# A four-layer graph kernel: the first sweep's degrees through memory, and the end of layer 0 recut

## The chip, the cores and the metric

One core of one Trainium2 chip. The metric is the device time of one execution in microseconds (us); smaller is better. All data is fp32.

## The reference

x is 4096 x 128, adj is 4096 x 4096 and symmetric in its pattern only. Four layers, each added to x, each on a normalised copy of x:

```
h = max(layernorm(x), 0);  d = rsqrt(rowsum(adj) + 1e-6)
x += relu(batchnorm( (d[:,None] * adj * d[None,:]) @ (h @ W0 + b0) ))         # layer 0
h = max(layernorm(x), 0);  x1 = silu((adj @ h) @ W1 + b1)
x += silu((adj @ x1) @ W1 + b1)                                               # layer 1, a and b
h = max(layernorm(x), 0);  S = where(adj < 0.5 and off the diagonal, exp(-(1/adj - 1/mu)^2 / (2 sigma^2)), 0)
x += S @ (h @ W2 + B2)                                                        # layer 2
h = max(layernorm(x), 0);  a = adj + I;  d3 = rsqrt(rowsum(a))
x += (d3[:,None] * a * d3[None,:]) @ (h @ W3) + b3                            # layer 3
```

The batch norm of layer 0 needs the mean and variance of every column over all 4096 rows, so nothing of layer 1 can start before the last row of layer 0.

## The kernel before

The adjacency lies in memory as 8 x 8 tiles of 512 x 512 (1 MB), too much to keep, so each layer reads it again. A *product* is one tile times one *panel* (512 rows) of a layer's operand: four matmuls of 128 x 128 by 128 x 512, eight instructions in the profile, added up in a PSUM bank per row of tiles. There are 64 products for each of five passes (layer 1 has two). Tiles go through nine slots (`tiles`), and up to layer 1 a tenth, the third slot of `weights`. Eight PSUM banks are split into three "main", two "chain" and three "small".

A planner (`Planner`, L133) writes one list of steps, and each engine walks that list and issues its own part, in that order, with semaphores between engines. SyncE issues all tile loads in one queue (L634 to L649), each behind the step that frees its slot. A *visit* is one tile's stay in a slot.

The first sweep (`rows` in `sweeps`, L94) visits all 64 tiles by rows. VectorE adds the eight tiles of a row (`row_add`, L887 to L902), then folds the four blocks of the sum to two and to one (L900, L901). TensorE's `fold` (L1118) sums over the columns; VectorE copies the sums (L906, L907); POOL takes the power -1/2 (L683), multiplies the panel's support by it to make layer 0's operand (L689), and makes a diagonal matrix (L694), with which TensorE spreads the degrees over all partitions (`degree_row`, L1124). Only then can a product with that panel be made. The input side of a panel is `norm` (VectorE and POOL, L673 and L677), `scale` (ScalarE, L759), `transpose` (L1100), a bias matmul (L1054, from a bias that VectorE splits into three bf16 parts) and `support` (L1110).

In this sweep the products on and below the diagonal and three above it are made, 39 in all, as soon as planner ticks and holds (`STAGES`, `SUPPORTS_AT`, `HOLD`, `LONG_HOLD`) let them; ScalarE takes each row's sum out of its bank (`chain_evacuate`, L738). The second sweep (L95) makes the other 25 by rows; VectorE adds each row's two parts (L924), multiplies by the degree row (L929) and takes batch-norm statistics (L930). Then `batch_norm` (L931), and for each panel `bn_apply` (ScalarE, L766), `untranspose` (L1094), the addition to x (L968), `norm` and `scale`, of which layer 1's operand is made.

Of the kernel before, what the change touches and what calls it, by code (L numbers as in the profile page):

```python
# [40 lines left out]
MAIN_BANKS, CHAIN_BANKS, SMALL_BANKS = 3, 2, 3  # L41
IN, L0, L1A, L1B, L2, L3 = "input", 0, 1, 2, 3, 4
# [5 lines left out]
SUPPORTS_AT = (0, 0, 11, 12, 25, 34, 39, 46)  # L48
BIAS_PARTS = 3
# [11 lines left out]
LONG_HOLD = 16  # L61
X_REST_AT = 11


def kept_in_dram(i, j):

    return KEPT[i][j] == "x"


def early_layer0(i, j):  # L70
# [6 lines left out]
    IN: [(0, "norm"), (1, "scale"), (3, "transpose"), (4, "support")],  # L77
    "degree": [(0, "fold"), (5, "degree_row")],
# [7 lines left out]
MAKES = {("degree", "fold"): (L0, 3), ("batch_norm", "scale"): (L1A, 2), (L1A, "dense"): (L1B, 2),  # L86
# [3 lines left out]
def sweeps():  # L90
# [3 lines left out]
    rows = [(i, j, False, j <= i or early_layer0(i, j)) for i in up for j in fresh_last(i, range(NP - 1, i, -1)) + [i]]  # L94
# [13 lines left out]
class Step:  # L108


    def __init__(self, kind, layer=None, i=0, j=0, visit=None, k=None, e=None, bank=None, bank_uses=0, bank_free=None,
                 first=False, last=False, operand=None, products=0, ready=None, stages=None,
                 norm=None, ev=None, ev_free=0, rows=None, rows_free=0, ht=None, ht_free=0, ht_e=None,
                 support=None, diag_free=0, acc_free=0, chain_count=0, main_count=0, n=None):
# [13 lines left out]
        self.diag_free, self.acc_free = diag_free, acc_free  # L128
        self.chain_count, self.main_count = chain_count, main_count
        self.n = n  # L130


class Planner:  # L133
    def __init__(self):
# [8 lines left out]
        self.summing_rows = False  # L143
# [20 lines left out]
    def stage(self, panel):  # L164
# [19 lines left out]
        elif what == "untranspose":  # L184
            panel.e = self.small("untranspose", layer=layer, i=i, ev=panel.ev, ready=panel.ready).e
# [5 lines left out]
        elif what == "norm":  # L191
# [5 lines left out]
            if layer in ("batch_norm", L2):  # L197
                s.e = panel.e
            if layer == L1B:
                s.silu, s.biased = panel.silu, panel.biased  # L200
                self.silu_norms[s.silu] = s.norm
# [20 lines left out]
        elif what == "fold":  # L222
            self.made["fold", i] = self.small("fold", i=i, support=self.made["support", i],
                                              diag_free=self.made.get(("degree_row", i - 1), -1) + 1).e
            made_by = ("pool", i)
        elif what == "degree_row":
            panel.e = self.small("degree_row", i=i).e
            self.made["degree_row", i] = panel.e
# [9 lines left out]

    def run_due(self):
# [6 lines left out]
        kept = [t for t in self.late if t[0] <= len(self.visits) - (LONG_HOLD if t[3] > t[2] and t[1] == L0 else HOLD)]  # L246
# [14 lines left out]
    def product(self, v, layer, i, j, kind):  # L261
# [25 lines left out]
        if kind == "chain":  # L287
# [3 lines left out]
            if (layer, i) == (L0, NP - 1):  # L291
                self.take_until(self.made, ("degree_row", i))

                self.emit("layer0_evacuate", i=i, chain_count=n + 1, e=self.made["degree_row", i])
        elif layer == L0:
            self.take_until(self.made, ("degree_row", i))
            self.emit("layer0_evacuate", i=i, bank=g.bank, k=k, chain_count=self.made["partial", layer, i],
                      e=self.made["degree_row", i])
# [74 lines left out]
    def tile_loads(self):  # L373
# [4 lines left out]
        for t, s in enumerate(self.steps):  # L378
# [4 lines left out]
            if s.kind == "product":  # L383
                v.k = s.k + 1
            elif s.kind == "row_add":

                v.added = s.visit + (1 if s.n else 2)
                if s.n == 1:
                    last[s.visit - 1] = t
            elif s.kind == "radial_mask":  # L390
                v.radial = s.ready[1]
# [26 lines left out]
    def run(self):  # L418
        all_sweeps = sweeps()
        for main, chain, tiles in all_sweeps:  # L420
            for i, _, m, ch in tiles:
                for key, on in ((("main", main, i), m), (("chain", chain, i), ch)):
                    self.size[key] = self.size.get(key, 0) + on
        for n, (main, chain, tiles) in enumerate(all_sweeps):
            if main == L1A:
                self.layer0_visits = len(self.visits)
            if chain == L0:
                for i in range(NP):

                    self.begin(IN, i, SUPPORTS_AT[i])  # L430
# [7 lines left out]
            self.summing_rows = chain == L0  # L438
            self.run_due()
            for i, j, m, ch in tiles:  # L440
                if (main, i, j) == (L0, 2, NP - 1):

                    self.emit("layer3_degrees", e=self.made["fold", NP - 1])
                v = len(self.visits)
                self.visits.append(Step("visit", i=i, j=j))
                if chain == L0:
                    self.emit("row_add", visit=v, i=i, n=v % NP, last=v % NP == NP - 1,
                              acc_free=self.made.get(("fold", i - 2), -1) + 1)
                    if j == i:
                        self.begin("degree", i, self.tick)  # L450
                if m:
                    self.product(v, main, i, j, "main")
                if ch:
                    if self.due.get((chain, j), 1 << 30) <= self.tick and not self.summing_rows:
# [3 lines left out]
                if chain == L0:  # L458
                    self.tick += 1
# [9 lines left out]
def graph_layers_kernel(nc, x_in, adj_in, w0, b0, gamma, beta, w1, b1, w2, b2, mu, sigma, w3, b3, out):  # L469
# [5 lines left out]
    with ExitStack() as ctx:  # L475
# [7 lines left out]
        kept = nc.dram_tensor("kept_weights", [NP, NP, P, B, PANEL], fp32, kind="Internal").ap()  # L483
        tiles = sb("tiles", [P, TILE_SLOTS, B, PANEL])
# [14 lines left out]
        diag = sb("diag", [P, B, P])  # L499
        w_sb = sb("w_sb", [P, 4, P])  # L500
        biases = sb("biases", [BIAS_PARTS, 2, P])
        bias_rows = sb("bias_rows", [P, 2, P])
        bias_rest = sb("bias_rest", [BIAS_PARTS, P])
        bias_sum = sb("bias_sum", [BIAS_PARTS, P])
        bias_part = ctx.enter_context(nc.sbuf_tensor("bias_part", [BIAS_PARTS, P], bf16))
        bias_parts = ctx.enter_context(nc.sbuf_tensor("bias_parts", [BIAS_PARTS, P], bf16))
        bf16_ones = ctx.enter_context(nc.sbuf_tensor("bf16_ones", [BIAS_PARTS, P], bf16))
# [15 lines left out]
        ln_var = sb("ln_var", [P, 2, B])  # L523
        ln_negmean = sb("ln_negmean", [P, 2, B])
# [640 lines left out]
```

## Time and profile before

| | |
|---|---|
| median of 3 runs | 1258.23 us (1257.52 to 1261.98) |
| profiled execution | 1261.74 us |
| its span, first to last instruction | 1259.8 us |
| TensorE busy | 1190.9 us (95%), granted clock 0.986 |
| VectorE, ScalarE, POOL busy | 750.7, 617.5, 145.1 us |
| first product of layer 0 starts | 39.73 us |
| last of layer 0's sums is read from | 313.45 us |
| first product of layer 1 starts | 325.09 us |

A row of a timeline has the start, the time from the first to the last of the instructions merged into it, the engine, the line, and in brackets how long the engine was idle before and what ended that. A product of eight instructions at full speed is 3.43 us.

### The profile page before, as it was taken

Reading aid. Unit: us, or ns where it says so; the run is one execution under the profiler, and the core shown is the slowest. Engines: PE = TensorE matmul, PEld = TensorE weight load, DVE = VectorE, ACT = ScalarE, POOL = GpSimd, SP = SyncE. Lnnn points to the kernel's source line nnn. Section 1 sums busy time; section 2 is a strip of 40 time slices with the busy share of each in tenths; the row PEclk is TensorE's granted clock in tenths of the full one; section 3 lists DMA queues with packets and bytes.
Section 4 is the critical chain, followed back from the end, with each engine's and each line's share of the span. In section 5 each row is a group of like instructions: output and inputs, shape, how many; then the busy total and the mean of one; then the engine's idle time right before and its main releaser. Section 6 shows DMA issues by size and latency. Waiting matters only on the chain.

```text
span 1259.8 us, 8811 instructions
## 1 busy us (share of the span) xinstructions
PE 1190.9 (95%) x3100; PEld 556.2 (44%) x3100; DVE 750.7 (60%) x822; ACT 617.5 (49%) x437; POOL 145.1 (12%) x92
## 2 busy tenths in 40 slices
PE   2789999999799999999999999999999999999998
PEld 1434444444344444444445444444444444444444
DVE  7789766112685765666647567777467666741123
ACT  2113000000788887797765778887527485810000
POOL 2464222010330000000001000000110000000000
PEclk9899999999799999999999999999999999999999
DMA  9999887887289779486699545554765755648871
GB/s 364 422 366 366 335 319 276 293 305 268 95 304 398 301 296 346 159 316 253 275 390 367 209 158 180 187 193 174 277 228 229 300 209 225 218 171 303 305 272 33
DMA packets 51226, 336.51 MB, mean 267 GB/s; under 512 B 5610, under 2 KB 10480, under 8 KB 10608
## 3 DMA queue, kind: packets, MB, share of 16 engines
q1 hardware_dynamic: 41616, 303.06, 64.0%
q10 hardware_dynamic: 9568, 32.91, 6.5%
q8 instruction: 25, 0.41, 0.1%
q14 instruction: 17, 0.14, 0.0%
HBM read 303.44 MB, written 32.51 MB: 267 GB/s over the span
## 4 chain that ended last, share of the span: by engine, by line
PE 83%; DVE 6%; issue 4%; POOL 3%; ACT 2%; DMA 2%; SPq 0%; DVEq 0%; ACTq 0%; POOLq 0%
PE main L1080 52%; PE chain L1080 27%; PE small L1087 2%; DMA tiles<-in_adj_dram 2%; DVE weights L1018 1%; DVE recips L1020 1%; POOL d L683 1%; PE small L1110 1%; DVE weights L1025 1%; POOL ln_rstd L673 1%; DVE recips L896 1%; POOL operand_b L689 1%; ACT recips L795 1%; PE small L1094 1%; ACT recips L796 1%
## 5 line engine op out<-in xcount | busy, mean ns | idle before, releaser
L1080 PE MATMUL main<-tiles,operand_b 128*128 128x512 f32 x792 | 348.2, 594 | 1.1 <-POOL operand_b L689 1.1
L1080 PE MATMUL chain<-tiles,operand_b 128*128 128x512 f32 x688 | 315.7, 605 | 16.6 <-POOL operand_b L689 16.6
L1080 PE MATMUL main<-tiles,operand_a 128*128 128x512 f32 x512 | 227.6, 597 | 3.5 <-issue 3.5
L1080 PEld LDWEIGHTS main<-tiles,operand_b 128*128 128x128 f32 x792 | 148.8, 191 | 178.9 <-issue 178.9
L1080 PEld LDWEIGHTS chain<-tiles,operand_b 128*128 128x128 f32 x688 | 132.5, 194 | 183.3 <-issue 183.3
L1018 DVE TENSOR_TENSOR weights<-tiles,recips 128x2048 f32<-128x2048 f32 x64 | 147.0, 2297 | 89.9 <-ACT recips L796 73.1
L1025 DVE SCALAR_TENSOR_TENSOR weights<-tiles,recips 128x2048 f32<-128x2048 f32 x64 | 148.0, 2313 | 72.5 <-ACT recips L805 72.5
L804 ACT ACTIVATE recips<-recips,radial 128x2048 f32<-128x2048 f32 x64 | 127.9, 1999 | 80.3 <-DVE recips L1020 75.7
L1080 PEld LDWEIGHTS main<-tiles,operand_a 128*128 128x128 f32 x512 | 97.1, 192 | 121.5 <-issue 121.5
L1020 DVE SCALAR_TENSOR_TENSOR recips<-weights,recips 128x2048 f32<-128x2048 f32 x64 | 146.7, 2292 | 2.2
L795 ACT ACTIVATE recips<-tiles,tiny 128x2048 f32<-128x2048 f32 x64 | 127.6, 1993 | 34.3 <-DVE weights L1025 33.4
L1080 PE MATMUL main<-weights,operand_a 128*128 128x512 f32 x288 | 128.4, 592 | 0.8 <-issue 0.8
L805 ACT ACTIVATE recips<-recips,radial 128x2048 f32<-128x2048 f32 x64 | 128.2, 2003 | 2.1
L796 ACT ACTIVATE recips<-recips 128x2048 f32<-128x2048 f32 x64 | 122.3, 1910 | 2.0
L896 DVE TENSOR_TENSOR recips<-recips,tiles 128x2048 f32<-128x2048 f32 x44 | 104.7, 2380 | 5.3 <-DMA tiles<-in_adj_dram 1.8
L738 ACT ACTIVATE partial<-chain 128x512 f32<-128x512 f32 x28 | 16.5, 588 | 178.4 <-PE chain L1080 178.4
L1080 PE MATMUL chain<-weights,operand_a 128*128 128x512 f32 x224 | 100.5, 593 | 1.9 <-DVE weights L1025 1.9
L673 POOL TENSOR_TENSOR ln_rstd<-ln_var,minus_half 128x4 f32<-128x4 f32 x32 | 56.0, 1751 | 393.3 <-DVE ln_var L845 355.5
L1080 PEld LDWEIGHTS main<-weights,operand_a 128*128 128x128 f32 x288 | 54.1, 190 | 66.0 <-issue 66.0
L1080 PEld LDWEIGHTS chain<-weights,operand_a 128*128 128x128 f32 x224 | 42.2, 190 | 54.0 <-issue 51.2
L957 DVE TENSOR_TENSOR sums_t<-main,partial 128x512 f32<-128x512 f32 x21 | 14.5, 688 | 75.3 <-PE main L1080 75.3
L708 POOL TENSOR_SCALAR_AFFINE_SELECT weights<-weights 128x2048 f32<-128x2048 f32 x8 | 15.3, 1916 | 376.0 <-DVE weights L1025 376.0
(102 smaller groups left out, 583.0 us busy)
## 6 DMA issues: line engine op xcount, KB each, us to landing
tiles<-in_adj_dram SPq DMA_DIRECT2D x249, 1024.0 KB, 5.6
kept_weights<-weights ACTq DMA_DIRECT2D x29, 1024.0 KB, 7.6
weights<-kept_weights SPq DMA_DIRECT2D x29, 1024.0 KB, 4.8
weights<-in_adj_dram SPq DMA_DIRECT2D x9, 1024.0 KB, 6.5
out_dram<-scratch ACTq DMA_DIRECT2D x8, 256.0 KB, 2.3
x<-in_x_dram SPq DMA_DIRECT2D x1, 1536.0 KB, 24.1
x<-in_x_dram SPq DMA_DIRECT2D x1, 512.0 KB, 5.1
w_sb<-in_L_gnn_W_dram ACTq DMA_DIRECT2D x3, 64.0 KB
```

Source lines behind the costliest of these rows:

```text
L673: nc.gpsimd.tensor_tensor(ln_rstd[:, h, :], ln_var[:, h, :], minus_half[:, 0:B], ALU.pow)\
L738: nc.scalar.activation(partial[:, s.i, :], banks[s.bank][:, :], ACT.Copy)\
L795: then(nc.scalar.activation(y, tile_of(s.visit), ACT.Ln, bias=tiny[:, 0:1]))
L796: nc.scalar.activation(y, y, ACT.Exp, scale=-1.0).then_inc(recip_seeded, 1)
L804: then(nc.scalar.activation(y, y, ACT.Square, bias=radial[:, 2:3]))
L805: nc.scalar.activation(y, y, ACT.Exp, scale=radial[:, 4:5]).then_inc(exp_done, 1)
L896: nc.vector.tensor_tensor(acc, acc, tile, ALU.add).then_inc(rows_added, 1)
L1018: then(nc.vector.tensor_tensor(t, tile_of(s.visit), y, ALU.mult))
L1020: nc.vector.scalar_tensor_tensor(out=flat(y), in0=flat(t), scalar=2.0, in1=flat(y), op0=ALU.subtract, op1=ALU.mult).then_inc(recip_done, 1)
L1025: nc.vector.scalar_tensor_tensor(out=weights[:, s.n % S_SLOTS, :, :], in0=tile_of(s.visit), scalar=CUTOFF, in1=recips[:, s.m % Y_SLOTS, :, ...
L1080: last = nc.tensor.matmul(bank[:, :], operand_of[s.layer][:, B * s.j + b, :], moving[:, b, :], start=s.first and b == 0, stop=s.last and b ...
L1087: last = nc.tensor.matmul(small[s.bank][:, b * P:b * P + P], sums_t[:, s.ev % 2, b * P:b * P + P], w_sb[:, 3 if s.layer == L3 else 1, :], ...
```

## The change

The first sweep is no longer written by ticks: a new function gives each row of tiles a fixed list of orders, dealt out behind its eight visits. Row i issues product (i,0), then (i-1,i-1), then an early product, then (i,1) to (i,i-1); the input of panel i+1 is made in the same row. Row 1 visits its tile (1,0) first.

```diff
+FIRST_ROW = ("norm 0 norm 1", "scale 0 transpose 0", "scale 1 support 0", "transpose 1 support 1", "", "", "", "")
+INPUT_ORDERS = {0: ("norm",), 4: ("scale", "transpose"), 5: ("support",)}
+    def first_sweep(self, rows):
...
+                todo = [f"product {i} 0", f"product {i - 1} {i - 1}"][::1 if i > 1 else -1]
+                todo += [f"product {i - 2} {i - 1}"] if i >= 2 and early_layer0(i - 2, i - 1) else []
+                todo += [f"product {i} {j}" for j in range(1, i)]
...
+                s = self.emit("row_add", visit=v, i=i, n=n, last=n == NP - 1)
...
+                if n == NP - 1:
+                    self.emit("fold", i=i)
+                    self.emit("degrees", i=i)
+                run(orders[n])
```

The fold writes into a bank of its own use (`row_sums` in main bank 1). ScalarE, not VectorE, reads it, and scales the operand block by block behind POOL's power; a product waits for each block by itself. The bias is added by POOL behind the support, and the bias matmul, its splitting, the diagonal and the degree rows by matmul go.

```diff
+                elif s.kind == "degrees":
+                    act.wait_ge(folds_done, s.i + 1)
+                    nc.scalar.activation(deg_in[:, blocks], row_sums[:, blocks], ACT.Copy, bias=DEG_EPS)
+                    nc.scalar.activation(row_sum[:, blocks], row_sums[:, blocks], ACT.Copy).then_inc(sums_read, 1)
+                    act.wait_ge(support0_biased, s.i + 1)
+                    act.wait_ge(degree_ready, s.i + 1)
+                    for n in range(B * s.i, B * s.i + B):
+                        nc.scalar.activation(operand_of[L0][:, n, :], support0[:, n, :], ACT.Copy, scale=d0[:, n:n + 1])\
+                            .then_inc(operand0_ready, 1)
```

VectorE folds the sum of the first seven tiles to two blocks before the eighth, and adds the eighth in two halves; the eighth tiles of rows 0 to 2 are loaded in two halves, and x in four pairs of panels (at the start and behind visits 7, 15 and 31) instead of two parts. The small layer-norm buffers get eight slots instead of two.

Product (7,7) moves behind product (0,4) of the second sweep. There the degrees of all rows are transposed (`degree_rows`), written to memory, and read back spread over all partitions, for which VectorE's first evacuation waits.

```diff
+                elif s.kind == "degree_rows":
+                    nc.scalar.activation(degree_line, small[s.bank][0:NBLK, 0:P], ACT.Copy)\
                         .then_inc(small_taken[s.bank], 1)
+                    wait_taken(act, s.e)
+                    act.dma_start(degrees[:, :], degree_line).then_inc(degrees_stored, 16)
+                elif s.kind == "degree_rows_load":
+                    act.wait_ge(degrees_stored, 16)
+                    act.dma_start(degree_rows.rearrange("p i n -> p (i n)"),
+                                  degrees.rearrange("(a n) p -> a (n p)", a=1).broadcast_to([P, N]))\
+                        .then_inc(degree_rows_loaded, 16)
```

Row 6 keeps its chain bank to the last product (6,7): one VectorE instruction multiplies the bank by the degree row. Batch norm multiplies mean and gamma while POOL makes the power. Panel 0 of layer 1 goes through apply, untranspose, addition, norm and scale in two halves of two blocks, and the first product waits for blocks 0 and 1 singly and for blocks 2 and 3 together.

```diff
+                    if s.held:
+                        dve.wait_ge(degree_rows_loaded, 16)
+                        dve.wait_ge(products_done, s.k + 1)
+                        nc.vector.tensor_tensor(part, banks[s.bank][:, :], degree_rows[:, s.i, :], ALU.mult)\
+                            .then_inc(chain_taken, 1)
...
+                        if by_half and b < HALF:
+                            pe.wait_ge(first_scaled, b + 1)
+                        elif by_half and b == HALF:
+                            wait_operand(s.operand)
```

## Rows read from the trace of the kernel before

**Rows 1.** The page: the span in 40 equal slices, busy tenths.

```profile
PE   2789999999799999999999999999999999999998
```

**Rows 2.** By stage: window, length, busy of PE, PEld, DVE, ACT, POOL; clock; DMA.

```profile
45.00:60.00 15.00, 12.11 (x45) 7.83 (x44) 10.92 (x8) 4.51 (x9) 1.98 (x2) 0.77 1.02 423
...
165.00:180.00 15.00, 14.63 (x30) 6.38 (x31) 14.11 (x7) 1.19 (x2) 3.27 (x2) 0.89 0.72 267
...
225.00:313.30 88.30, 88.30 (x207) 38.79 (x205) 14.49 (x24) 1.19 (x2) 7.00 (x3) 1.00 0.80 288
```

**Rows 3.** The chain of waits in order of time: start, us, what.

```profile
237.81 75.55 PE main L1080 x176
```

**Rows 4.** Timeline of PE in the first sweep.

```profile
39.73 5.20 PE L1080 MATMUL chain<-tiles,operand_b 128*128 128x512 f32 x8 [5.90 <-POOL operand_b L689]
...
88.65 3.67 PE L1080 MATMUL chain<-tiles,operand_b 128*128 128x512 f32 x8 [1.09 <-POOL operand_b L689]
...
123.90 0.60 PE L1100 MATMUL small<-ident,rows 128*128 128x128 f32 x4
124.34 1.02 PE L1124 MATMUL small<-diag,ones 128*128 128x512 f32 x2
...
125.61 1.16 PE L1110 MATMUL small<-w_sb,rows_t 128*128 128x128 f32 x8
126.61 7.03 PE L1080 MATMUL chain<-tiles,operand_b 128*128 128x512 f32 x16
...
133.47 0.95 PE L1118 MATMUL small<-ones,recips 128*128 128x1 f32 x8
134.28 3.68 PE L1080 MATMUL chain<-tiles,operand_b 128*128 128x512 f32 x8
140.38 7.11 PE L1080 MATMUL chain<-tiles,operand_b 128*128 128x512 f32 x16 [2.41 <-POOL operand_b L689]
...
165.37 8.80 PE L1080 MATMUL chain<-tiles,operand_b 128*128 128x512 f32 x16 [2.41 <-POOL operand_b L689]
```

**Rows 5.** Timeline of DVE: the ends of rows 0, 5 and 7.

```profile
27.56 2.29 DVE L896 TENSOR_TENSOR recips<-recips,tiles 128x2048 f32<-128x2048 f32 x1 [0.34 <-DMA tiles<-in_adj_dram]
29.89 1.23 DVE L900 TENSOR_TENSOR recips<-recips 128x1024 f32<-128x1024 f32 x1
31.14 0.69 DVE L901 TENSOR_TENSOR recips<-recips 128x512 f32<-128x512 f32 x1
...
189.59 0.16 DVE L906 COPY row_sum<-small 128x4 f32<-128x4 f32 x1 [9.99 <-PE small L1118]
...
209.03 0.69 DVE L901 TENSOR_TENSOR recips<-recips 128x512 f32<-128x512 f32 x1
```

**Rows 6.** Timeline of POOL: the power of a row's degrees, twice.

```profile
134.77 3.03 POOL L683 TENSOR_TENSOR d<-deg_in,minus_half 128x4 f32<-128x4 f32 x1 [15.72 <-DVE deg_in L907]
...
223.46 1.01 POOL L683 TENSOR_TENSOR d<-deg_in,minus_half 128x4 f32<-128x4 f32 x1 [25.06 <-DVE deg_in L907]
```

**Rows 7.** Timeline of all engines from layer 0's last sum to layer 1's first product.

```profile
313.45 0.69 DVE L924 TENSOR_TENSOR partial<-main,partial 128x512 f32<-128x512 f32 x1 [1.29 <-PE main L1080]
...
316.27 0.55 POOL L702 TENSOR_TENSOR bn_rstd<-bn_var,minus_half 128x1 f32<-128x1 f32 x1 [42.72 <-DVE bn_var L934]
...
317.43 1.52 ACT L766 ACTIVATE sums_t<-partial,bn_affine 128x512 f32<-128x512 f32 x2 [78.99 <-DVE bn_affine L940]
...
322.01 1.02 POOL L673 TENSOR_TENSOR ln_rstd<-ln_var,minus_half 128x4 f32<-128x4 f32 x1 [5.19 <-DVE ln_var L842]
...
323.34 1.65 ACT L759 ACTIVATE operand_a<-x,ln_shift,ln_rstd 128x128 f32<-128x128 f32 x4 [2.96 <-POOL ln_shift L677]
...
325.09 5.88 PE L1080 MATMUL main<-tiles,operand_a 128*128 128x512 f32 x8 [3.47 <-issue]
```

**Rows 8.** The page: DMA issues, count, KB each, median us from issue to landing.

```profile
kept_weights<-weights ACTq DMA_DIRECT2D x29, 1024.0 KB, 7.6
...
x<-in_x_dram SPq DMA_DIRECT2D x1, 1536.0 KB, 24.1
```

More of the change, by code:

```diff
@@ L76 @@
 STAGES = {
-    IN: [(0, "norm"), (1, "scale"), (3, "transpose"), (4, "support")],
-    "degree": [(0, "fold"), (5, "degree_row")],
+    IN: [(0, "norm"), (0, "scale"), (0, "transpose"), (0, "support")],
     "batch_norm": [(0, "bn_apply"), (2, "untranspose"), (2, "norm"), (3, "scale")],
@@ L198, in stage @@
                 s.e = panel.e
+            if layer == "batch_norm" and i == 0:
+                s.e_first = panel.e_first
             if layer == L1B:
@@ L245, in run_due @@
         ready = [t for t in self.late if self.due.get((t[1], t[3]), 1 << 30) <= self.tick]
-        kept = [t for t in self.late if t[0] <= len(self.visits) - (LONG_HOLD if t[3] > t[2] and t[1] == L0 else HOLD)]
+        kept = [t for t in self.late if t[0] <= len(self.visits) - (HOLD)]
         if kept or ready:
@@ L385, in tile_loads @@
             elif s.kind == "row_add":
-                v.added = s.visit + (1 if s.n else 2)
+                v.added = s.adds + (s.n == 0)
                 if s.n == 1:
-                    last[s.visit - 1] = t
+                    last[s.before] = max(last[s.before], t)
             elif s.kind == "radial_mask":
@@ L441, in run @@
                 if (main, i, j) == (L0, 2, NP - 1):
-                    self.emit("layer3_degrees", e=self.made["fold", NP - 1])
+                    self.emit("layer3_degrees")
                 v = len(self.visits)
                 self.visits.append(Step("visit", i=i, j=j))
[L446 to L450, printed above, removed]
                 if m:
-                    self.product(v, main, i, j, "main")
+                    self.product(v, main, i, j, "chain" if main == L0 and held_to_the_end(i) else "main")
+                if (main, i, j) == LAST_ROW_AFTER:
+                    self.small("degree_rows")
+                    self.product(self.last_row, L0, NP - 1, NP - 1, "chain")
                 if ch:
-                    if self.due.get((chain, j), 1 << 30) <= self.tick and not self.summing_rows:
+                    if self.due.get((chain, j), 1 << 30) <= self.tick:
                         self.product(v, chain, i, j, "chain")
@@ L729, in _ @@
             for s in steps:
[L730 removed]
+                if s.kind in ("transpose", "degree_rows") or s.kind == "support" and s.layer == IN:
                     act.wait_ge(small_done, s.e + 1)
@@ new lines, in _ @@
+                        nc.vector.tensor_tensor(acc, tile_of(s.before), tile, ALU.add).then_inc(rows_added, 1)
+                    elif s.n and not s.last:
+                        dve.wait_ge(rows_added, s.adds - 1)
+                        nc.vector.tensor_tensor(acc, acc, tile, ALU.add).then_inc(rows_added, 1)
+                    elif s.last:
+                        first, second = tile[:, 0:2, :], tile[:, 2:4, :]
+                        half = acc[:, 0:2, :]
+                        then(nc.vector.tensor_tensor(half, half, first, ALU.add))
+                        if s.visit in HALVED_VISITS:
+                            dve.wait_ge(second_half_loaded[s.visit], 16)
+                        nc.vector.tensor_tensor(half, half, second, ALU.add).then_inc(rows_added, 1)
+                        dve.wait_ge(rows_added, s.adds)
@@ L1072, in _ @@
                         pe.wait_ge(ones_added, B * s.ones)
-                    wait_operand(s.operand)
+                    by_half = s.layer == L1A and s.first and s.i == s.j == 0
+                    if not by_half:
+                        wait_operand(s.operand)
                     group, evacuations = s.bank_free
+                    if s.first and s.bank == ROW_SUMS_BANK:
+                        pe.wait_ge(sums_read, NP)
                     if s.first and evacuations:
```

350 lines of the change are left out of this document (208 added, 142 removed).

## The prediction, made before any run of the changed kernel

> **What bounds the kernel now.** I read the page's slices first [rows 1]: of 40 slices of 31.5 us, only the first three and the eleventh show TensorE under nine tenths. So time can be won before about 95 us and around 320 us, the end of layer 0, but a 9 can still hide a tenth. The table by stage splits that part [rows 2]: from 45 to 60 us the DMA share is 1.02 at 423 GB/s and TensorE is busy 12.11 of 15 at a granted clock of 0.77, so the loads are the bound there; from 165 to 180 us the loads are down to 267 GB/s, and TensorE is busy 14.63 at a clock of 0.89; from 225 to 313.3 us TensorE is busy all 88.30 us at 1.00 and nothing else matters. The chain of waits gives the unit [rows 3]: 176 instructions, which are 22 products of 8, in 75.55 us, 3.434 us each. Layer 0's 64 products need 219.8 us; the first starts at 39.73 [rows 4] and the last ends at 313.3, 273.6 us later. The 53.8 us between are waits, small work and slow clock.
>
> One row's end shows the waits [rows 4]: fold at 133.47, one product at 134.28 while the operand is made, then 2.41 us idle until 140.38. What it waits for is POOL's power (3.03 us) and then its multiplication [rows 6]; with VectorE at rest the power takes 1.01. A gap of 2.41 can cost more than itself: behind the same gap at 165.37, the 16 matmul instructions of two products took 8.80 us instead of 6.87, and that stretch has the clock of 0.89 [rows 2], part of it at the 1.2 GHz level; behind 1.09 idle at 88.65 one product took 3.67, nearly full speed. And VectorE, which must read each fold, sat idle 9.99 us at 189.59 until TensorE, behind its products, had made it [rows 5]; the next row's additions, and the tile slots they free, waited with it.
>
> **Start, unchanged but for a little.** In row 0 the eighth tile has landed at 27.5, and VectorE's previous addition ended 0.34 earlier, at 27.2 [rows 5]. New order behind it: half addition 1.23, two half tiles of 1.23, then 0.69: 31.6 to 31.7 against 31.83 now. Then fold, two ScalarE copies, power, and one scaled copy per block instead of a whole POOL multiplication: the first product starts near 37.8 instead of 39.73. This buys nothing by itself, because rows 1 and 2 wait for loads.
>
> **Rows 1 and 2, bound by the loads.** Behind tile 7 come 16 tiles of 1.0486 MB and two x pairs of 0.524 MB: 17.8 MB at 423 GB/s are 42.2 us, so tile 23 lands at 69.7, and tile 22 at 67.2. VectorE then needs 2.29 + 1.23 + 1.23 + 1.23 + 0.69 = 6.7 us: sums at 73.9, fold done at about 75. VectorE by itself (six additions of 2.38 with their gaps, three halves, 0.7, norm 1.7: 20.4 us a row) keeps this pace. I followed which step frees the slot of each load: the tightest is visit 16, which waits for product (0,0), over at about 43 us, while the queue still holds work until 50; visit 22 waits for (1,0), visit 31 for (3,0), each issued more than ten us before its turn. The rest of x now goes in three pairs behind visits 7, 15 and 31 instead of 1.5 MB at once. VectorE's only remaining wait on TensorE is for the accumulator of two rows before. TensorE's blocks 1 and 2 (6 products and two panels' transposes and supports) end near 73, so the sums, not TensorE, are last: 75 us is the point where the count begins.
>
> **From 75 us to the end of layer 0, bound by TensorE.** Row 3's sums come at about 94, TensorE's work on that row ends at 97; from row 4 a block (23 us and more) is longer than eight loads (20 us), so TensorE never waits for data again. The sum: 58 products x 3.434 = 199.2; four panels' transpose and support, 0.44 + 1.00 each [rows 4], 5.8; five folds of 0.81, 4.1; the transpose of the degrees, 0.3 (between the 0.1 of one matmul of a fold and the 0.6 of four transposes); one place where the support follows its transpose at once and waits for ScalarE's copy, 0.7 (0 to 0.9; the bias matmul that filled part of it is gone). Gone are eight bias matmuls and eight degree-row products, 0.96 from 124.34 to the next [rows 4].
>
> Then the gap behind each fold, five times. VectorE's two small instructions become two ScalarE copies of 128x4 out of PSUM. The trace has none: the nearest are VectorE's copy of the same shape, 0.16 [rows 5], and ScalarE's over 128 columns, four in 1.65 or 0.41 each [rows 7]; I take 0.2 each, near the first, because there are only four columns. The Trainium skill prices them ("ScalarE: Activation LUTs", What ACT_TABLE_LOAD costs): a fixed 186 ns plus 0.833 ns per column, 0.19 us; by it the sum would not move by 0.1 us. From the fold's end to the power 0.5 (the two copies and a signal), power 3.03 since VectorE still adds, first block 0.5 and 0.2 of signals: 4.2 to 4.3 behind the fold's end, less the 3.43 of the covering product: 0.9 us, from 0 (power at 1.01) to the old 2.41. Five times 0.9 is 4.5. At 0.9 I expect no clock loss (the 1.09 gap had none), and put 0.9 for one half-cold restart at 75 us. Behind the last fold three products cover everything.
>
> Sum: 75 + 199.2 + 5.8 + 4.1 + 0.3 + 0.7 + 4.5 + 0.9 = 290.5 against 313.3: **22.8 us less**.
>
> **The end of layer 0.** Now 313.45 to 325.09, 11.64 us [rows 7]. Row 6 keeps its bank: one of two 0.69 instructions goes, 0.72. Two of three small batch-norm steps behind the power remain and don't wait for each other: 0.2. The first panel by halves: from the apply at 317.43 to the power at 322.01 are 4.58 us of apply, transposes, addition and statistics; two blocks instead of four save between nothing and 2.3, and I take 1.5, since most of it goes by the column (the apply, 0.76 a piece in the row of two, would be near 0.6, since one block of 128 columns is 0.41 in the row of four). The power on two columns is between 0.55 for one and 1.02 for four, 0.3 less. And the first product waits for one ScalarE block, 0.6 with its signal, instead of four, 1.75 from 323.34 to 325.09: 1.15 less. The second half follows some 1.9 us behind, and the cold matmuls of the two first blocks take 2.9 (5.88 for four [rows 7]): no new wait. Together 0.72 + 0.2 + 1.5 + 0.3 + 1.15: **3.9 us** (0.9 if the halves gain nothing, 4.9 if all halve).
>
> **Moved and hidden.** The round trip through memory: store behind (0,4), load of 2 MB issued at about 214, behind row 7's last chain product. Rows of size one to two MB take 7.6 us or, behind a full queue, 24.1 [rows 8]; VectorE needs it before row 3 of the last sweep, whose first product needs bank 0 back, at about 256. Nothing else on ScalarE's queue waits then. The bias addition on POOL, one per panel, has a row to spare. Behind layer 0 the products and the order of the layers stay, and I shift them as a block.
>
> **Total.** 26.7 us. The profiled execution took 1261.74 (span 1259.8 and 1.94 around it), so it becomes 1235.0; it was 3.5 above the median of the runs, 1258.23, so the median becomes **1231.5**.
>
> **Rivals.** First (0.12): the rows keep their old pace. Now the last sums come at 209.7, row 0's at 31.8, so 25.4 us a row [rows 5]; if loads or VectorE hold that, the fold of row 2 ends at 83.3, row 3 at 108.8, row 4 at 134.2, row 5 at 159.6, then TensorE's 27 and 29 us: 215.7, end 305.3, gain 8.0 + 3.9, **1246**. Against it: much of that pace was VectorE waiting for folds (9.99 in one row), which the change takes away. The Trainium skill ("DMA: Bandwidth & Descriptors", Specifications) speaks for it: it gives a core about 358 GB/s of HBM, by which a row with an x pair would be an estimated 24.9 us. The trace shows 423 over 15 us [rows 2], and the measurement decides. Second (0.12): the chain behind a fold is no shorter (ScalarE busy or slow out of PSUM): gaps of 2.41 and three clock losses of 1.93 as at 165.37 add 5 x 1.5 + 5.8 = 13.3: **1245**. Third, the other side (0.04): the degree rows come late. VectorE stands at row 7's evacuation until they land, bank 0 is not given back, and TensorE stops before row 3; this starts when the load takes over 41 us, and costs a microsecond for each further one; over 68 us the kernel is slower than before (at 90 us it would be **1280**). The slowest like row is 24.1 us. My own case has 0.68, other mishaps 0.04.
>
> **Numbers.** Own range 1226 (no gaps behind folds, warm restart) to 1237. For 8 in 10 it reaches down to 1224 and up to 1246, over the two smaller gains. Within 0.5% (6.3 us) of now is what a measurement can't tell from no change: 0.03; slower 0.04; faster 0.93.
>
> **What would show it.** Right: sums of row 2 near 74 us, DMA over 400 GB/s until about 110 us, gaps under 1.2 us behind folds, last layer-0 product ending near 290, 7.6 us from there to layer 1's first. Wrong: DMA under 390 GB/s from 30 to 70 us; VectorE waiting for folds; gaps with a clock under 1.00 behind row 3; VectorE or TensorE stopping for the degree rows between 220 and 260.

## The result and the profile after

The changed kernel takes 1238.22 us (median, 1234.44 to 1238.42, 4 runs) against 1258.09 for the kernel before in the same session; the ratio is 0.9828, with a 95% interval of 0.9801 to 0.9856. It is faster by 1.7%, and the median lies 6.7 us above the forecast of 1231.5. The profiled execution took 1238.42 us, with a span of 1236.7 at a mean granted clock of 0.989.

Where the 23.3 us between the two profiled executions came from: the last of layer 0's sums is read at 293.32 instead of 313.45 (20.1 us); from there to the first product of layer 1 are 7.73 us instead of 11.64 (3.9) [rows 7]; behind it 0.9 went back; the time around the span is 0.2 shorter.

What the 20.1 us are made of shows on TensorE between its first product of layer 0 and the end of its last, before and then after (columns of [rows 2]):

```profile
39.73:313.30 273.57, 255.75 (x663) 118.73 (x663) 152.23 (x155) 26.04 (x52) 76.83 (x35) 0.97 0.85 325
```

```profile
38.31:293.15 254.84, 244.40 (x642) 114.91 (x642) 149.05 (x143) 32.34 (x89) 56.60 (x26) 0.97 0.93 361
```

The first product comes 1.4 us earlier, and the stretch is 18.7 us shorter. In it TensorE idles 10.4 us instead of 17.8 (7.4 less); the products (L1080, L1206) are busy 230.1 instead of 232.0 (1.9 less); its other matmuls take 14.3 instead of 23.7 (9.5 less), and what is gone among them are the bias matmuls and the degree rows. So the largest part is work taken off TensorE, and waits come second.

The page's slices of TensorE (busy tenths, 30.9 us each) answer to [rows 1].

```profile
PE   1699999998999999999999999999999999999998
```

Below nine tenths are only the first two slices (to 62 us, before the first three), the end of layer 0 (the eleventh slice before, now the tenth, 278 to 309 us) and the last, which has an 8 before as well and was passed over in the reading of [rows 1]. The table by stage of the kernel after, with the columns of [rows 2]:

```profile
45.00:60.00 15.00, 10.08 (x29) 5.75 (x30) 14.37 (x18) 1.71 (x6) 6.67 (x3) 0.72 1.01 417
60.00:75.00 15.00, 11.91 (x31) 5.78 (x31) 14.08 (x9) 3.14 (x8) 3.11 (x2) 0.84 1.02 419
75.00:90.00 15.00, 15.00 (x39) 7.20 (x38) 14.38 (x17) 2.17 (x7) 6.49 (x4) 0.87 1.01 418
105.00:150.00 45.00, 44.73 (x134) 22.05 (x134) 43.37 (x42) 9.69 (x26) 14.31 (x8) 1.00 1.01 421
205.00:293.30 88.30, 88.30 (x208) 38.90 (x207) 14.37 (x24) 0.86 (x2) 5.43 (x1) 1.00 0.88 317
```

The loads are saturated until 150 us, at 417 to 421 GB/s. Between 45 and 90 us the clock is 0.72 to 0.87, and that is where the profile departs from the forecast. The timeline of PE after, where fold 1 is at 54.38 and fold 2 at 80.53 (L1248):

```profile
38.31 5.19 PE L1206 MATMUL chain<-tiles,operand_b 128*128 128x512 f32 x8 [3.38 <-ACT operand_b L834]
...
54.38 1.87 PE L1248 MATMUL main<-ones,recips 128*128 128x1 f32 x8 [4.92 <-DVE recips L1011]
56.11 6.53 PE L1206 MATMUL main<-tiles,operand_b 128*128 128x512 f32 x8
62.48 7.03 PE L1206 MATMUL chain<-tiles,operand_b 128*128 128x512 f32 x16
71.82 0.83 PE L1232 MATMUL small<-ident,rows 128*128 128x128 f32 x4 [2.31 <-ACT rows L860]
73.43 2.05 PE L1240 MATMUL small<-w_sb,rows_t 128*128 128x128 f32 x8 [0.78 <-ACT rows_t L821]
75.27 5.42 PE L1206 MATMUL main<-tiles,operand_b 128*128 128x512 f32 x8
80.53 0.95 PE L1248 MATMUL main<-ones,recips 128*128 128x1 f32 x8
...
152.09 10.54 PE L1206 MATMUL chain<-tiles,operand_b 128*128 128x512 f32 x24 [0.50 <-ACT operand_b L834]
...
301.05 5.24 PE L1206 MATMUL main<-tiles,operand_a 128*128 128x512 f32 x8 [0.55 <-ACT operand_a L853]
```

Two waits and two stretches of slow clock lie ahead of fold 2. Behind 4.92 us without work the product (2,0) takes 6.53 instead of the 3.68 of a product behind a fold at full clock [rows 4]; behind 2.31 us for ScalarE's scaled rows the support takes 2.05 instead of 1.13 and the next product 5.42. The long gap of 2.41 behind a fold [rows 4] is down to 0.50 at 152.09 and is the largest left there. VectorE's sums of row 2, and its first step behind the degree rows' load, in its timeline after:

```profile
74.41 0.69 DVE L1011 TENSOR_TENSOR recips<-recips 128x512 f32<-128x512 f32 x1
...
229.34 0.69 DVE L1045 TENSOR_TENSOR partial<-partial,weights 128x512 f32<-128x512 f32 x1 [47.67 <-DMA weights<-degrees]
...
293.32 0.69 DVE L1033 TENSOR_TENSOR partial<-chain,weights 128x512 f32<-128x512 f32 x1 [1.29 <-PE chain L1206]
```

The sums of row 2 end at 75.1, but their fold waits for TensorE until 80.53. In ScalarE's timeline after is what TensorE's 2.31 us wait was for: the scale stands behind row 0's evacuation of its chain.

```profile
69.54 0.60 ACT L816 ACTIVATE partial<-chain 128x512 f32<-128x512 f32 x1 [9.13 <-PE chain L1206]
70.04 1.64 ACT L860 ACTIVATE rows<-x,ln_shift,ln_rstd 128x128 f32<-128x128 f32 x4
```

That chain's last product (0,1) ends at 69.5 on TensorE itself; so TensorE waits for an engine that had been idle 9.13 us waiting for TensorE.

### The profile page after: what moved, and what is told of

Its sections match the earlier page's. It is cut to its first block, busy times and chain, and to the rows that moved or that the text cites. A ratio compares the mean times of both kernels' runs of the same rounds, so it can differ in the third digit from the quotient of the medians.

```text
span 1236.7 us, 8778 instructions
## 1 busy us (share of the span) xinstructions
PE 1178.5 (95%) x3077; PEld 551.0 (45%) x3077; DVE 745.7 (60%) x807; ACT 624.9 (51%) x478; POOL 128.6 (10%) x85
## 4 chain that ended last, share of the span: by engine, by line
PE 85%; DVE 5%; ACT 3%; DMA 3%; issue 1%; POOL 1%; SPq 0%; DVEq 0%; ACTq 0%
PE main L1206 52%; PE chain L1206 30%; DMA tiles<-in_adj_dram 3%; PE small L1213 2%; DVE weights L1139 1%; DVE recips L1141 1%; ACT recips L902 1%; PE small L1240 1%; DVE weights L1146 1%; ACT recips L903 1%; PE main L1248 1%; POOL d L772 0%; ACT operand_a L860 0%; PE small L1232 0%; DVE recips L1001 0%
## 5 line engine op out<-in xcount | busy, mean ns | idle before, releaser
L1206 PE MATMUL main<-tiles,operand_b 128*128 128x512 f32 x784 | 348.4, 599 | 0.0
L1206 PE MATMUL chain<-tiles,operand_b 128*128 128x512 f32 x696 | 313.5, 596 | 4.2 <-ACT operand_b L834 4.2
L1206 PEld LDWEIGHTS main<-tiles,operand_b 128*128 128x128 f32 x784 | 149.0, 193 | 178.4 <-issue 177.9
L1206 PE MATMUL main<-tiles,operand_a 128*128 128x512 f32 x512 | 226.9, 596 | 0.6 <-ACT operand_a L853 0.6
L1206 PEld LDWEIGHTS chain<-tiles,operand_b 128*128 128x128 f32 x696 | 131.4, 191 | 165.4 <-issue 163.9
L1146 DVE SCALAR_TENSOR_TENSOR weights<-tiles,recips 128x2048 f32<-128x2048 f32 x64 | 148.0, 2313 | 73.9 <-ACT recips L912 73.9
L1206 PEld LDWEIGHTS main<-tiles,operand_a 128*128 128x128 f32 x512 | 96.9, 191 | 118.1 <-issue 118.1
L1206 PE MATMUL main<-weights,operand_a 128*128 128x512 f32 x288 | 128.4, 592 | 0.8 <-issue 0.8
L1206 PE MATMUL chain<-weights,operand_a 128*128 128x512 f32 x224 | 102.2, 601 | 1.9 <-DVE weights L1146 1.9
L1001 DVE TENSOR_TENSOR recips<-recips,tiles 128x2048 f32<-128x2048 f32 x38 | 90.3, 2376 | 7.2 <-DMA tiles<-in_adj_dram 4.2
L1206 PEld LDWEIGHTS main<-weights,operand_a 128*128 128x128 f32 x288 | 54.1, 190 | 66.0 <-issue 66.0
L1206 PEld LDWEIGHTS chain<-weights,operand_a 128*128 128x128 f32 x224 | 42.8, 193 | 55.0 <-issue 52.2
## 6 DMA issues: line engine op xcount, KB each, us to landing
weights<-degrees ACTq DMA_DIRECT2D x1, 2048.0 KB, 10.1
```

The lines of the kernel that those rows point to most:

```text
L1001: nc.vector.tensor_tensor(acc, acc, tile, ALU.add).then_inc(rows_added, 1)
L1146: nc.vector.scalar_tensor_tensor(out=weights[:, s.n % S_SLOTS, :, :], in0=tile_of(s.visit), scalar=CUTOFF, in1=recips[:, s.m % Y_SLOTS, :, ...
L1206: last = nc.tensor.matmul(bank[:, :], operand_of[s.layer][:, B * s.j + b, :], moving[:, b, :], start=s.first and b == 0, stop=s.last and b ...
```

## Experiments

Unless said, each starts from the changed kernel. Runs of one kernel can lie 4 to 7 us apart, so the width of a band is part of the finding.

**E0, the changed kernel again.**

> The changed kernel once more, as the base of the others in this run: 1238 us in most executions, some 4 less in one whose granted clock is higher (0.994 against 0.982 to 0.989).

1237.67 us (1233.72 to 1240.67, 5 runs). The profiled execution is the fastest of them, 1233.72, and shows where executions of the same program part. Its timeline of PE:

```profile
61.58 7.03 PE L1206 MATMUL chain<-tiles,operand_b 128*128 128x512 f32 x16
70.92 0.63 PE L1232 MATMUL small<-ident,rows 128*128 128x128 f32 x4 [2.31 <-ACT rows L860]
72.33 1.13 PE L1240 MATMUL small<-w_sb,rows_t 128*128 128x128 f32 x8 [0.78 <-ACT rows_t L821]
73.30 3.60 PE L1206 MATMUL main<-tiles,operand_b 128*128 128x512 f32 x8
76.73 0.95 PE L1248 MATMUL main<-ones,recips 128*128 128x1 f32 x8
```

The same wait of 2.31 us, but no slow clock behind it (granted 1.00 from 60 to 90 us): fold 2 comes at 76.73, 3.8 earlier. Of that, 2.9 lie behind the wait and 0.9 ahead of it, in the product (2,0), which took 5.61 here. The wait costs its length always and the clock sometimes: eight profiles here have it, and in six of them the product behind it took 5.05 to 5.62, in two (E0, and E7 below) 3.60.

**E1, row 2's input one place earlier.**

```
-  for what in INPUT_ORDERS.get(n, ())
+  place = {0: ("norm",), 3: ("scale", "transpose"), 5: ("support",)} if i == 2 else INPUT_ORDERS
+  for what in place.get(n, ())
```

> Row 2 scales and transposes panel 3 behind product (1,1) instead of behind (0,1), so ScalarE does it before it takes row 0's sum out of its bank. My theory: the fold of row 2 is late (80.5 us, its sums stand at 75.1) because of a 2.31 us wait for that scaling and because TensorE runs at the lower clock for the support and the product behind it. Without the wait TensorE should reach the fold at about 74 and stand before the sums: fold at 75 to 76, layer 0's last product 4 to 5.5 us earlier (288 to 289), total 1233 to 1234.5. Rival: the slow clock comes from the 4.92 us gap before the fold of row 1 alone and stays for its time whatever comes between; then only the 2.3 us of the wait go, less what the fold then waits for: about 1236. Third: the loads or VectorE take over in row 3 at once and give nothing: 1238.

1234.73 us (1233.74 to 1236.52), 2.9 below E0's median. The 2.31 us wait is gone, fold 2 is at 75.87 and now waits 1.66 us for VectorE's sums. The product (2,0) is as slow as before (6.52). So without the wait for the scale, and the clock that it sometimes takes along, fold 2 stands where the sums allow it. Layer 0's last product ends at 289.9, just behind the 288 to 289 that I expected, and the median is just above the 1233 to 1234.5.

**E7, the 4.9 us gap filled.**

```
   elif s.kind == "fold":
+      if s.i == 1:
+          for _ in range(5):
+              nc.tensor.matmul(<free part of the bank>, ones, <480 columns of ones>)
       pe.wait_ge(blocks_added, s.i + 1)
```

> Five matmuls of 480 columns whose result nobody reads are put in the 4.9 us in which TensorE waits for the sums of row 1, ahead of fold 1; all else is as in the changed kernel. My theory, that the product (2,0) behind this gap takes 6.5 us instead of 3.6 because TensorE's granted clock has fallen to its 1.2 GHz level after the idle time: with the gap filled the product takes 3.6 to 3.9, the two products behind it start 2.7 us earlier, and as row 2's sums at 75.1 are then last, fold 2 comes at 76 to 78 instead of 76.7 to 80.5: 1233 to 1236 us. Rival, that the low clock at this place has another cause than the idle time: the product takes 6.5 all the same, fold 2 as before, 1237 to 1239 us.

1235.24 us (1233.26 to 1235.39). Its timeline of PE:

```profile
50.65 4.19 PE L1247 MATMUL main<-ones 128*128 128x480 f32 x10
54.67 0.95 PE L1251 MATMUL main<-ones,recips 128*128 128x1 f32 x8
55.48 3.68 PE L1206 MATMUL main<-tiles,operand_b 128*128 128x512 f32 x8
...
75.85 1.05 PE L1251 MATMUL main<-ones,recips 128*128 128x1 f32 x8 [0.85 <-DVE recips L1011]
```

The product behind the fold takes 3.68 instead of 6.53, and fold 2 again waits for the sums. Useless work bought 2.4 us against E0's median: the low clock there came from the idle time. In the eleven other profiles of the changed kernel and its variants, where a gap ahead of fold 1 stayed, that product took 5.21 to 6.74. E1 and E7 take away different causes and end at the same place, 75.9, because VectorE's sums are last once either is gone.

**E4, VectorE held back behind the fold.**

```
-  if s.i >= 2: dve.wait_ge(folds_done, s.i - 1)
+  if s.i >= 1: dve.wait_ge(sums_read, s.i)
```

> VectorE waits again, before the second tile of each row, until the sums of the row before have been read, as it had to in the kernel before. If that freedom is where the 20 us come from, as the idle 9.99 us in the kernel before suggests, most of 5 to 10 us come back (1243 to 1248). My theory from the changed trace: VectorE has 4 to 15 us to spare from row 3 on (row 4's sums would move from 117.5 to 121.7, its fold is at 123.8; row 7's from 181.7 to 195 or so, its fold is at 199.4), so no fold moves: 1238 to 1239.

1235.09 us (1234.66 to 1236.34): less, not more. POOL's power and VectorE's addition beside it, first in the changed kernel, then in E4:

```profile
79.99 2.29 DVE L1001 TENSOR_TENSOR recips<-recips,tiles 128x2048 f32<-128x2048 f32 x1
...
81.83 1.32 POOL L772 TENSOR_TENSOR d<-deg_in,minus_half 128x4 f32<-128x4 f32 x1 [4.37 <-ACT row_sum L830]
...
174.87 2.29 DVE L1001 TENSOR_TENSOR recips<-recips,tiles 128x2048 f32<-128x2048 f32 x1 [1.83 <-DMA tiles<-in_adj_dram]
...
175.39 2.64 POOL L772 TENSOR_TENSOR d<-deg_in,minus_half 128x4 f32<-128x4 f32 x1 [1.23 <-ACT row_sum L830]
```

```profile
126.22 1.01 POOL L772 TENSOR_TENSOR d<-deg_in,minus_half 128x4 f32<-128x4 f32 x1 [2.59 <-ACT row_sum L830]
...
126.25 2.31 DVE L998 TENSOR_TENSOR recips<-tiles,weights 128x2048 f32<-128x2048 f32 x1 [2.39 <-ACT row_sum L830]
```

In both rows of the changed kernel the power ends 0.87 us after the addition that was running when it began (82.28 and 83.15; 177.16 and 178.03). In E4 it starts ahead of the addition (by 0.02 to 0.39) and takes 1.01 or 1.02, in every row where both stand, and no gap is left behind any fold. The idle time behind folds thus hangs on which of the two begins first, in the row shown by a few hundredths, not on how much VectorE has to do. By the traces this is worth 0.8 us net: from fold 2 to the end of layer 0 E4 has 211.86 us and the changed kernel 212.62, though fold 3 of E4 waits 0.55 for its sums. The rest of the 2.6 between the medians is not explained; E0's own runs lie up to 7 us apart.

**E5, POOL's multiplication again** (one per panel, in place of ScalarE's four scaled copies, so that a product waits for the whole operand).

```
-  nc.scalar.activation(operand[n], support[n], ACT.Copy, scale=d0[:, n])      # four, one per block
+  nc.gpsimd.tensor_tensor(operand[blocks], support[blocks], d, ALU.mult)
```

> The operand is scaled again by one POOL multiplication per panel behind its power instead of four ScalarE copies; all else stays. The gaps behind the folds of rows 2 to 6 are 0.1, 0.1, 0.5, 0.8 and 0 us now. If the chain is what the second rival said, they grow by POOL's 2.35 us less the first copy's 0.5: about 1.9 each, 9 to 10 us in all with row 1's, and up to 1.9 more for each after which the clock falls: 1246 to 1252. If the multiplication hides behind the covering product: 1238 to 1240.

1240.76 us (1238.32 to 1243.24), 3.1 above E0 where I expected 8 to 14, and just above the 1238 to 1240 of the other case. Two of its gaps in the timeline of PE:

```profile
129.38 3.67 PE L1206 MATMUL chain<-tiles,operand_b 128*128 128x512 f32 x8 [1.15 <-POOL operand_b L777]
...
153.60 10.54 PE L1206 MATMUL chain<-tiles,operand_b 128*128 128x512 f32 x24 [1.15 <-POOL operand_b L777]
```

The gaps behind folds 2 to 6 are 0.60, 0.30, 1.15, 1.15 and 0.90, not 2: the power takes 1.0 to 2.7 us there, where before it took 3.03 in most rows [rows 6], since VectorE began an addition right ahead of it each time; and the clock stays at 1.00 behind 90 us. The bands of E5 and E0 overlap, but the traces agree with the medians: from fold 2 to the end of layer 0 E5 takes 216.3 us, the changed kernel 212.6 and E0 213.4. Scaling by block is worth 3 to 4 us.

**E10, both improvements.** E1's edit and, from row 4 on, E4's wait.

```
+  if s.i >= 4: dve.wait_ge(sums_read, s.i)
-  if s.i >= 2: dve.wait_ge(folds_done, s.i - 1)
+  elif s.i >= 2: dve.wait_ge(folds_done, s.i - 1)
```

> Two edits that each helped a different stretch are put together: row 2's scale and transpose one place earlier (as in E1), and from row 4 on VectorE starts the second addition of a row only once ScalarE has read the fold before it (as in E4, but not in rows 1 to 3, which the loads bound). My theory, that the chain behind a fold costs TensorE only where POOL's power (3.03 us beside VectorE's addition, 1.01 alone) runs into the next product's end: fold 2 near 76 as in E1, power 1.01 and no idle time behind the folds of rows 4 to 7, so some 1 us less than E1: 1232.5 to 1234.5 us. Rival, that VectorE's freedom to run ahead is what carries the later rows: VectorE waits up to 10 us for a fold in rows 5 to 7, the slots come free later, TensorE waits for data, and the time is E1's or more, 1235 to 1240.

1233.17 us (1232.14 to 1234.09), ratio 0.9797 (0.9777 to 0.9818): the fastest kernel here, 4.5 below E0's median and with a band of 2 us instead of 7. From fold 3 to the end of layer 0 it takes 190.7 us where E1 takes 192.8: E1's gaps behind folds 4 to 6 (0.56, 0.50, 0.27) are gone, and the medians are 1.6 apart. Its folds in the timeline of PE:

```profile
75.76 1.05 PE L1251 MATMUL main<-ones,recips 128*128 128x1 f32 x8 [1.33 <-DVE recips L1014]
...
97.00 1.05 PE L1251 MATMUL main<-ones,recips 128*128 128x1 f32 x8 [0.56 <-DVE recips L1014]
...
119.93 0.95 PE L1251 MATMUL main<-ones,recips 128*128 128x1 f32 x8
...
193.94 0.95 PE L1251 MATMUL main<-ones,recips 128*128 128x1 f32 x8
```

**E12, work put back on TensorE.** E10 with one matmul of 480 columns ahead of each fold.

> E10 with one matmul of 480 columns, whose result nobody reads, ahead of each row's fold, 0.84 us each (ten took 4.19 in E7). It stands for the bias and degree-row products that the change took out of TensorE's queue. My theory, that rows 0 to 2 are bound by loads and sums and rows 3 to 7 by TensorE: nothing for the first three, 0.3 in row 3 (which waits 0.56 for its sums), 0.84 in each of rows 4 to 7: 3.6 us more, 1236 to 1237.5. Rival, that loads or sums set the pace of the later rows too: 1233 to 1234.5.

1236.44 us (1234.68 to 1238.09), 3.3 more than E10; the same rows:

```profile
75.85 1.05 PE L1253 MATMUL main<-ones,recips 128*128 128x1 f32 x8 [1.63 <-DVE recips L1014]
76.76 5.38 PE L1209 MATMUL chain<-weights,operand_b 128*128 128x512 f32 x8
...
98.86 0.95 PE L1253 MATMUL main<-ones,recips 128*128 128x1 f32 x8
122.49 0.95 PE L1253 MATMUL main<-ones,recips 128*128 128x1 f32 x8
...
198.92 0.95 PE L1253 MATMUL main<-ones,recips 128*128 128x1 f32 x8
```

Fold 2 is where it was. From fold 4 to fold 7 the difference to E10 grows from 2.56 to 4.98, 0.81 a row: the added matmul one for one. Fold 3 is 1.86 later, where I expected 0.3: behind the wait ahead of fold 2 the clock fell here, and the product took 5.38 where E10's took 3.68. Of the 5.0 us at fold 7 some 1.7 are thus clock and not work, and the 3.3 between the medians, though inside the range that I gave, may hold some of the same. Up to fold 3 of E10, at 97 us, the sums still count (0.56 of waiting); behind it only TensorE.

**E2, the first panel of layer 1 whole**, and **E11**, the same edit on E10.

```
-  if layer == "batch_norm" and i == 0:    # by halves; the same in four other places
+  if False:
```

> The first panel of layer 1 is made whole, as before the change, and not in two halves; row 6 keeps its bank. My theory, that the halves bought 1.5 + 0.3 + 1.15 = 3.0 us of the 3.9 at the end of layer 0, of which layer 1 gave 0.95 back: from the last sum's first read to layer 1's first product 10.7 us instead of 7.7, and the whole 2 to 3 us slower than the changed kernel: 1239.5 to 1241 us. Rival, that layer 1 absorbs a later start, since the wait there for ScalarE has nothing to do with the first product: 10.7 at that place, but the whole within 1 us of the changed kernel, 1237 to 1239.

> E10 with the first panel of layer 1 made whole and not in two halves. On the changed kernel (E2) the first product of layer 1 came 2.7 us later behind the last sum, but the medians differed by 0.3 us only, within a band of 4.7; E10's runs lie within 2. If what the halves win at that place reaches the end: 1235.3 to 1236.5 us, 2 to 3 more than E10. If layer 1 takes most of it back: 1233 to 1234.3.

E2 takes 1238.01 us (1237.00 to 1241.75), which is the rival's range and not mine; E11 takes 1235.69 (1233.96 to 1236.69), which is mine. From the last sum's first read to layer 1's first product E2 has 290.22 to 300.62, 10.40 us, and E11 290.54 to 301.26, 10.72; the changed kernel has 7.73 and E10 7.87. So the halves win 2.7 to 2.9 us there. E11's median is 2.5 above E10's; on the changed kernel the bands are too wide to tell, and E2 alone decides nothing. But E11's profiled execution lost another 2.6 us ahead of layer 0's end and made up 2.9 in the later layers. The first is in its timeline of PE:

```profile
75.84 1.50 PE L1251 MATMUL main<-ones,recips 128*128 128x1 f32 x8 [2.66 <-DVE recips L1014]
77.21 6.60 PE L1209 MATMUL chain<-weights,operand_b 128*128 128x512 f32 x8
...
301.26 5.50 PE L1209 MATMUL main<-tiles,operand_a 128*128 128x512 f32 x8 [3.48 <-issue]
```

The clock fell behind the wait ahead of fold 2, as in E12. The 2.9 in the later layers I did not resolve, so it is shown what the halves win at layer 1's first product, and not that all of it reaches the end.

**E9 and E8, the degree rows loaded six and three times**, one load behind the other.

```
+  for n in range(LOADS):
+      if n: act.wait_ge(degree_rows_loaded, 16 * n)
       act.dma_start(degree_rows, <degrees, to all partitions>).then_inc(degree_rows_loaded, 16)
-  dve.wait_ge(degree_rows_loaded, 16)
+  dve.wait_ge(degree_rows_loaded, 16 * LOADS)
```

> The degree rows are loaded six times, one load after the other, and VectorE waits for the sixth; all else is as in the changed kernel. One load took 10 us from its issue to VectorE's release, so the sixth lands near 280 us instead of 229. The prediction's third rival, that the time depends on these rows from a load of 41 us on: TensorE stops near 259 us for want of bank 0 and goes on near 281, and the kernel takes about 20 us more, 1255 to 1262 us. Were the rows not on the path at all: 1237 to 1239 us.

> The degree rows are loaded three times, one load after the other (with six, E9, VectorE was released at 276.5 instead of 229.3, TensorE stopped at 244.7 for 33.9 us, and the kernel took 1271.4 us). The release should come at 229.3 + 2 x 9.4 = 248.2. New theory, from E9: TensorE needs the bank of the first main sum at 244.7, some 2.1 us behind the release, so it stops for 5 to 6 us: 1242 to 1245 us. Rival, the prediction's figure: the rows are needed only at about 256 to 259, a load of up to 41 us is hidden: no stop, 1237 to 1239.

E9 takes 1271.44 us (2 runs), E8 1249.41 (2 runs). E8's release of VectorE and TensorE's stop, and TensorE's stop in E9:

```profile
254.17 0.69 DVE L1049 TENSOR_TENSOR partial<-partial,weights 128x512 f32<-128x512 f32 x1 [72.81 <-DMA weights<-degrees]
```

```profile
234.38 10.46 PE L1210 MATMUL main<-tiles,operand_b 128*128 128x512 f32 x24
256.28 22.68 PE L1210 MATMUL main<-tiles,operand_b 128*128 128x512 f32 x48 [11.44 <-issue]
```

```profile
278.62 23.31 PE L1210 MATMUL main<-tiles,operand_b 128*128 128x512 f32 x48 [33.87 <-issue]
```

Both stop at 244.8 and go on 2.1 us behind the release: 11.4 us idle in E8 for 11.7 more than E0's median, 33.9 in E9 for 33.8 more. My 1255 to 1262 for E9 and 1242 to 1245 for E8 were both too low: E9's because the rows are needed 11 to 14 us before the 256 to 259 that I had, E8's because three loads took 11.5 us each rather than 9.4. In the order of products the main sums of layer 0 alternate between two banks, so row 2's first product, not row 3's, needs row 0's bank back. One load of 10.1 us leaves 13.5 us to spare in the changed kernel (229.34 + 2.1 against the 245.0 at which that product starts there).

## Why the prediction was right, and where its size was off

**Start.** First product at 38.31, forecast 37.8; as said, it bought nothing, since fold 1 waits 4.92 us for its sums all the same.

**Rows 1 and 2 bound by the loads.** Right as to the loads: 417 to 421 GB/s, and the sums of row 2 at 75.1 against 73.9. The first rival, the old pace of 25.4 us a row, did not happen: folds 1, 2 and 3 of E10 (the first at 54.33) are 21.4 and 21.2 us apart, the former with an x pair among the loads. The changed kernel itself has 26.2 us between folds 1 and 2, as long as that rival's row, but its sums stood at 75.1, so that was TensorE and not the loads. The 358 GB/s of the Trainium skill ("DMA: Bandwidth & Descriptors", Specifications), which is given there as half of 716 GB/s for two cores, and by which an estimated 24.9 us would have stood, is passed by these stretches, in which one core ran.

**"The sums, not TensorE, are last: 75 us is the point where the count begins."** This is the step that failed. TensorE was last: fold 2 ended at 81.34, 6.3 late. I had added up TensorE's work for rows 1 and 2 at full speed (end near 73) and not followed ScalarE's queue, where the scale for panel 3 stands behind an evacuation that TensorE has yet to allow, nor charged the clock for TensorE's idle time while it waits for sums. I had allowed 0.9 for it behind 75 us; it came before. E1 and E7, each with one of the causes removed, put fold 2 at 75.9, where the sums are last indeed. Of the 6.3, TensorE's part is 4.6: in E1, E7 and E10 the product behind fold 2 starts at 76.7 or 76.8, 1.7 late, since the sums came at 75.1 and not 73.9 and the fold still had to follow.

**From there to the end of layer 0.** Forecast 215.5 us, measured 211.8 (81.34 to 293.15). The five gaps were sized at 0.9 each as the time from the covering product's start to the next product's, less 3.43; by that measure folds 2, 3, 4, 5 and 6 have 0.08, 0.09, 0.52, 0.76 and 0.41 (the last from six products in 21.01 us), 1.9 of the 4.5. That is 2.6 of the 3.7. The 0.9 for the clock behind 75 us is another part, as the clock was 1.00 from 81 us on, and the transpose of the degrees took 0.1 instead of 0.3. The copies were right (0.17 us each on ScalarE against 0.2 taken), and so was the block's scaling; the power, which I put at 3.03 throughout, took between 1.32 and 3.05. That it was TensorE's stretch is shown by E12. So 22.8 forecast became 20.1: 6.3 lost, 3.7 won back. Two errors partly cancelled here, and that the sum came within 2.7 us is in part luck.

**The second rival**, gaps of 2.41 with their clock losses, was priced too high too: E5, which restores POOL's multiplication, measures 3.1 us for it, not 13.3: its gaps are 0.30 to 1.15, and none took the clock along.

**The end of layer 0.** 3.9 forecast, 3.91 measured; the halves, 1.5 + 0.3 + 1.15, measure 2.7 to 2.9 at that place.

**Layers behind, moved as a block.** 0.9 longer in this profile. A wait of 1.05 us at 322.8 for ScalarE is new, but the same part of the other executions here lies between 2.0 below and 1.1 above the old 934.7 us, so I can't give it a cause.

**The third rival.** It did not happen, but its point of decision was wrong: 23.6 us of load (10.1 + 13.5), not 41. Of the difference, 11 us is the bank, which is needed at 245 and not 256, 5 the load, which was issued at 219.1 and not 214, and 2.1 the time from VectorE's release to the product. The slowest like row that I had named, 24.1 us [rows 8], would have reached it; the load itself took 10.1.

**The median.** I took 3.5 us off because the profile before lay that far above its median. The profile after lies 0.2 above its own. With 26.7 forecast and 23.3 measured between the profiles, that is the other half of the miss of 6.7. The median lies 1.2 us above the range of 1226 to 1237 that I called my own, and inside the 1224 to 1246 that I had opened for 8 in 10 only to take in rivals which did not happen.

## What to carry to other kernels

When a stretch is said to be bound by loads or sums, follow the other engines' queues through it as well: an instruction that stands behind an evacuation, and an engine that idles and comes back at half clock, can be later than the sums. Where a wait and the clock it may take along make runs scatter, moving the work one place or filling the gap narrowed the band as well as the time here (four or five runs each); it is no safeguard, since the wait that then stood ahead of fold 2 took the clock along in the profiles of E11 and E12. And a margin ("needed at 256") is to be read from the order in which banks are reused; lengthening the hidden transfer until the time moves checks it.

## What the runs showed of the hardware that was not expected

- The same idle time does not always lower the clock: 2.31 us ahead of 70.92 were followed by a product of 3.60 (granted clock 1.00), 2.31 us ahead of 71.82 by one of 5.42 (0.84 and 0.87 in the two stretches around it). With the support between them, 2.05 instead of 1.13, that is 2.9 us between two executions of one program.
- POOL's small power does not slow down beside VectorE's large addition; it waits for it: started 0.5 us into a 2.29 us addition it took 2.64, started 0.03 us ahead of one 1.01. In five rows of the changed kernel it ended 0.86 or 0.87 us behind the addition's end. The other way round, VectorE's addition took 3.17 instead of 2.29 when it began at 145.01 beside POOL's bias addition of 128x512 (144.53 to 146.03), but 2.31 when it began 0.03 behind the power. The Trainium skill ("Trainium Architecture — The Big Picture", What this means for kernel authors) says that the port pair of these two engines is locked, not split. The waits in these rows agree; that the power, once begun, hardly held up the addition is what they add.
- One core's loads held 417 to 421 GB/s for 100 us.
